# Two float32r pieces in place of three bf16 pieces for the scaled inputs of one attention stage

### Which function is being tuned?

```python
def _div_clamp_fp8(x, scale):
    y = jnp.clip(x.astype(jnp.float32) / scale, -FP8_MAX, FP8_MAX)
    y = y.astype(jnp.bfloat16).astype(jnp.float32)
    return _fp8_roundtrip(y)
def _fp8_linear_pertensor(x, wq, w_scale, in_scale):
    xq = _div_clamp_fp8(x, in_scale)
    return jnp.einsum('bsi,oi->bso', xq * in_scale, wq) * w_scale
...
ln_out = _ln(hidden_states, ln_w, ln_b)
q = _ln(_fp8_linear_pertensor(ln_out, wq, wq_scale, q_in_scale).reshape(b, s, g, hpg, d), qln_w, qln_b)
k = _ln(_fp8_linear_pertensor(ln_out, wk, wk_scale, k_in_scale).reshape(b, s, g, d), kln_w, kln_b)
v = _fp8_linear_pertensor(ln_out, wv, wv_scale, v_in_scale).reshape(b, s, g, d)
core = _gqa(q, k, v)
qx = _ln(_fp8_linear_pertensor(ln_out, wqx, wqx_scale, qx_in_scale).reshape(b, s, g, hpg, d), qxln_w, qxln_b)
kx, vx = jnp.split(jnp.einsum('bsi,oi->bso', cond, w_kv_x), 2, axis=-1)   # kx is normalised too
xout = _gqa(qx, kx, vx)
catq = _div_clamp_fp8(jnp.concatenate([core, xout], axis=-1), proj_smooth)
return jnp.einsum('bsi,oi->bso', catq, wproj) * (proj_in_scale * proj_w_scale)
```

### Which lines change?

The scaled inputs are kept as two float32r pieces (the rounded value, and the rest) and the weights wq, wqx, wk and wv as float32r, filled by the same casting DMAs as before. A product is four matmuls where it was six. One copy on ScalarE and one pair of subtractions on GpSimd remain of two and two for each sequence. To make room, some tiles share memory: `scaled` and `clipped` lie in `whole`, `xa` is `xn`, `pT` of the second attention lies in `wkv`, and `h` of the second feed-forward lies in its first weight.

```diff
-def stage_l1_xattn(nc, G, A, V):
+def stage_l1_xattn(nc, G, A, V, W):
...
-        pT = T.sb("pT", [P, 8, 2, D])
+        pT = W.wkv[:, :, :].rearrange("p c o -> p (c o)").rearrange("p (h c k) -> p h c k", h=8, c=2)
...
-        h = [T.sb(f"h{u}", [P, H1]) for u in range(2)]
+        h = [w[0][:, u * H1:(u + 1) * H1] for u in range(2)]
...
-        self.wq, self.wqx = T.sb("wq", [P, KC, S1], BF16), T.sb("wqx", [P, KC, S1], BF16)
-        self.wk, self.wv = T.sb("wk", [P, KC, S2], BF16), T.sb("wv", [P, KC, S2], BF16)
+        self.wq, self.wqx = T.sb("wq", [P, KC, S1], F32R), T.sb("wqx", [P, KC, S1], F32R)
+        self.wk, self.wv = T.sb("wk", [P, KC, S2], F32R), T.sb("wv", [P, KC, S2], F32R)
...
-        self.xa, self.xn = T.sb("xa", [P, D]), T.sb("xn", [P, D])
-        self.scaled, self.clipped = T.sb("scaled", [P, 4, D], BF16), T.sb("clipped", [P, 4, D], BF16)
+        self.xn = T.sb("xn", [P, D])
+        self.whole = T.sb("whole", [P, 4 * KC, P])
+        half = lambda j: self.whole[:, 4 * j:4 * j + 4, :].rearrange("p k t -> p (k t)").bitcast(BF16)\
+            .rearrange("p (j d) -> p j d", j=4)
+        self.scaled, self.clipped = half(0), half(1)
...
-        part = [T.sb(f"part{u}", [P, 3, 4 * KC, P], BF16) for u in range(2)]
+        part = [T.sb(f"part{u}", [P, 2, 4 * KC, P], F32R) for u in range(2)]
...
-                def take_first_part(b):
+                def keep_low_part(b):
                     pool.wait_ge(hi_ready, b + 1)
                     for j in range(0, 8, 4):
-                        nc.gpsimd.tensor_tensor(whole[:, j:j + 4, :], whole[:, j:j + 4, :], part[b % 2][:, 0, j:j + 4, :],
-                                                ALU.subtract).then_inc(rest_ready, 1)
-
-                def keep_last_part(b):
-                    pool.wait_ge(mid_ready, b + 1)
-                    for j in range(0, 8, 4):
-                        nc.gpsimd.tensor_tensor(part[b % 2][:, 2, j:j + 4, :], whole[:, j:j + 4, :],
-                                                part[b % 2][:, 1, j:j + 4, :], ALU.subtract).then_inc(parts_ready, 1)
+                        nc.gpsimd.tensor_tensor(part[b % 2][:, 1, j:j + 4, :], whole[:, j:j + 4, :],
+                                                part[b % 2][:, 0, j:j + 4, :], ALU.subtract).then_inc(parts_ready, 1)
...
-                def keep_middle_part(b):
-                    act.wait_ge(rest_ready, 2 * (b + 1))
-                    nc.scalar.copy(part[b % 2][:, 1, :, :], whole[:, :, :]).then_inc(mid_ready, 1)
...
                     return [(part[b % 2][:, r, source * KC + c, :], w[:, c, col:col + 512])
-                            for r in range(3) for c in range(KC)]
+                            for r in range(2) for c in range(KC)]
```

More of the change, by code:

```diff
@@ L18 @@
 BF16 = mybir.dt.bfloat16
+F32R = mybir.dt.float32r
 I32 = mybir.dt.int32
@@ L2640, in norm @@
         nc = self.nc
-        self.o.step(nc.vector.scalar_tensor_tensor(out=self.xa[:, :], in0=G.x[:, b, :], scalar=self.mv[:, 0:1],
+        wait(dve, self.scaled_ready, 2 * b)
+        self.o.step(nc.vector.scalar_tensor_tensor(out=self.xn[:, :], in0=G.x[:, b, :], scalar=self.mv[:, 0:1],
                                                    in1=W.lnw[:, :], op0=ALU.subtract, op1=ALU.mult))
         dve.wait_ge(self.x_rstd, b + 1)
-        wait(dve, self.scaled_ready, 2 * b)
-        nc.vector.scalar_tensor_tensor(out=self.xn[:, :], in0=self.xa[:, :], scalar=self.rstd[:, :], in1=W.lnb[:, :],
+        nc.vector.scalar_tensor_tensor(out=self.xn[:, :], in0=self.xn[:, :], scalar=self.rstd[:, :], in1=W.lnb[:, :],
                                        op0=ALU.mult, op1=ALU.add).then_inc(self.xn_ready, 1)
@@ L2681, in stage_l2_xattn @@
         xq = I.xq
-        whole = T.sb("whole", [P, 4 * KC, P])
-        part = [T.sb(f"part{u}", [P, 3, 4 * KC, P], BF16) for u in range(2)]
+        whole = I.whole
+        part = [T.sb(f"part{u}", [P, 2, 4 * KC, P], F32R) for u in range(2)]
         hstats = T.sb("hstats", [P, 2, 4, 6])
@@ L2706, in stage_l2_xattn @@
         xq_ready, x_turned = I.xq_ready, I.x_turned
-        whole_ready, hi_ready, rest_ready, mid_ready, parts_ready = (
-            T.sem("whole_ready"), T.sem("hi_ready"), T.sem("rest_ready"), T.sem("mid_ready"), T.sem("parts_ready"))
+        whole_ready, hi_ready, parts_ready = T.sem("whole_ready"), T.sem("hi_ready"), T.sem("parts_ready")
         kv_done, q_done, k_var, q_var, k_rstd, q_rstd, k_normed, q_normed = (
@@ L2804, in one @@
                         key_rstd(t)
-                    if b + 1 < B and i == 7:
-                        keep_last_part(b + 1)
                     if t < N and t % 2:
@@ L2818, in one @@
                         elif i == 5:
-                            take_first_part(b + 1)
+                            keep_low_part(b + 1)
                 pool.wait_ge(W.consts_made, W.CONSTS)
                 pool.wait_ge(W.rows_loaded, 16)
-                take_first_part(0)
-                keep_last_part(0)
+                keep_low_part(0)
                 pool.wait_ge(smooth_loaded, 16)
@@ L2945, in _, with keep_high_part @@
             def _(act):
-                def keep_first_part(b):
+                def keep_high_part(b):
                     act.wait_ge(whole_ready, b + 1)
@@ L3028, in one @@
                         if i == 5:
-                            keep_first_part(b + 1)
-                        elif i == 6:
-                            keep_middle_part(b + 1)
+                            keep_high_part(b + 1)
                 act.wait_ge(W.consts_made, W.CONSTS)
-                keep_first_part(0)
-                keep_middle_part(0)
+                keep_high_part(0)
                 steps(one)
@@ L3167, in stages_l1_l2_xattn @@
             V = TernaryWeights(nc, held)
-            stage_l1_xattn(nc, G, A, V)
+            stage_l1_xattn(nc, G, A, V, W)
             stage_l1_ffn(nc, G, A, W, V, I)
```

### Where does the old version spend its time?

One profiled execution on the slowest core, in us unless ns is written; L12 is line 12 of the kernel. 1 busy time (PEld: TensorE's weight loads), 2 busy tenths in 40 slices (PEclk: granted clock), 3 DMA queues, 4 the chain that ended last, 5 costly groups with the idle time before them and its releaser, 6 DMA issues. The chain is left out here.

```text
span 1885.4 us, 29601 instructions
## 1 busy us (share of the span) xinstructions
PE 1590.0 (84%) x9245; PEld 1122.1 (60%) x9326; DVE 1338.5 (71%) x3795; ACT 834.7 (44%) x2405; POOL 620.1 (33%) x750
## 2 busy tenths in 40 slices
PE   4898898695447999999897799998978999799984
PEld 3443344463224666666675688887854555788872
DVE  6799797798866888889887347566454333478876
ACT  3133454474534677667675233332331221344451
POOL 1300020675216788788784310111120001221000
PEclk9899999798668999999999899999989999899996
DMA  4255300200909100000000600000162222523200
GB/s 161 63 149 180 112 1 1 84 2 9 166 28 357 59 1 2 1 1 1 1 1 1 206 11 22 18 12 12 35 202 97 85 90 76 190 90 104 72 28 12
DMA packets 103592, 129.36 MB, mean 69 GB/s; under 512 B 14160, under 2 KB 89136, under 8 KB 99984
## 3 DMA queue, kind: packets, MB, share of 16 engines
q1 hardware_dynamic: 94448, 112.39, 18.5%
q0 software_dynamic: 8992, 15.08, 3.8%
HBM read 85.75 MB, written 46.94 MB: 70 GB/s over the span
## 5 line engine op out<-in xcount | busy, mean ns | idle before, releaser
L2464 PE MATMUL l2fa_psQ<-l2fa_xT,l2f_home 128*128 128x128 f32 x1024 | 123.8, 281 | 0.9 <-DMA l2f_home<-in_L2f_kvT 0.9
L2464 PEld LDWEIGHTS l2fa_psQ<-l2fa_xT,l2f_home 128*128 128x128 f32 x1024 | 120.7, 197 | 3.2 <-issue 1.6
L588 POOL TENSOR_TENSOR l0f_diag<-g_identb,l0f_mask 128x1024 bf16<-128x1024 bf16 x16 | 31.9, 2021 | 210.0 <-PE l0f_psA L879 191.6
L2961 ACT ACTIVATE l2x_probs<-l2x_psS,l2x_nmax 128x128 f32<-128x128 f32 x256 | 90.8, 376 | 15.0 <-DVE l2x_nmax L2880 14.9
L3247 POOL TENSOR_TENSOR route_rrms<-route_vrms,g_minus_half 128x1 f32<-128x1 f32 x8 | 5.7, 706 | 267.3 <-DVE route_vrms L3269 267.3
L2782 POOL TENSOR_TENSOR l2x_probs<-l2x_probs,l2x_rtotal 128x512 f32<-128x512 f32 x64 | 66.5, 1038 | 71.1 <-DVE l2x_rtotal L2886 71.1
L3832 POOL DMA_INDIRECT routed_rows<-rows,route_slot_of x32 | 31.4, 982 | 177.1 <-DMA rows<-moe_yg 168.4
L2791 POOL TENSOR_TENSOR l2x_vsm<-l2x_vraw,l2x_smooth_row 128x512 f32<-128x512 f32 x64 | 88.4, 1381 | 0.0
L3656 DVE COPY moe_xgT<-moe_psX 128x256 f32<-128x256 f32 x47 | 20.0, 425 | 92.7 <-PE moe_psX L3762 92.7
L3106 PEld LDWEIGHTS l2x_psS<-l2x_kT,l2x_qT 128*128 128x128 f32 x512 | 66.3, 191 | 23.9 <-issue 19.7
L1547 ACT ACTIVATE l2fa_probs<-l2fa_psS,l2fa_bias 128x128 f32<-128x128 f32 x128 | 45.2, 365 | 76.7 <-DVE l2fa_bias L1531 76.7
(11 more groups left out here) (564 smaller groups left out, 4643.9 us busy)
## 6 DMA issues: line engine op xcount, KB each, us to landing
rows<-l2x_zero SPq DMA_DIRECT2D x1, 18304.0 KB, 60.4
kT_ctx<-l0f_held SPq DMA_DIRECT2D x32, 256.0 KB, 3.5
v_ctx<-l0f_held SPq DMA_DIRECT2D x32, 256.0 KB, 3.6
l3a_kT<-kT_ctx SPq DMA_DIRECT2D x8, 1024.0 KB, 5.0
l3a_v<-v_ctx SPq DMA_DIRECT2D x8, 1024.0 KB, 5.9
l0f_wrow<-in_L_ffn_w SPq DMA_DIRECT2D x24, 256.0 KB, 2.9
moe_xg<-rows SPq DMA_DIRECT2D x47, 128.0 KB, 2.0
rows<-moe_yg SPq DMA_DIRECT2D x47, 128.0 KB, 1.7
```

The costliest lines, as they stand in the source:

```text
L2464: last = nc.tensor.matmul(psQ[bank][:, j, :], w[:, c, h * HD:(h + 1) * HD], xT[u][:, c, :], start=(c == 0), stop=(c == KC - 1))
L2961: last = nc.scalar.activation(probs[:, n % 2, j, :], psS[:, j, :], ACT.Exp, bias=nmax[:, n % 2, j:j + 1], scale=1.0, accum_out=total[:, n ...
```

### What were the times without the change?

| what | value |
|---|---|
| median time | 1890.98 us |
| the three executions timed | 1885.70, 1890.98, 1893.93 us |
| span of the profiled execution | 1885.4 us (its own time is not given apart; the lowest of the three, 1885.70, is nearest) |
| TensorE matmul busy | 1590.0 us (84%) |
| VectorE busy | 1338.5 us (71%) |
| ScalarE busy | 834.7 us (44%) |
| GpSimd busy | 620.1 us (33%) |
| this stage, 690 to 990 us: TensorE, VectorE, GpSimd, ScalarE busy | 278.8, 265.2, 242.3, 206.8 us of 300 |

### What happened to the run time?

Change in run time: -0.79%.

| | before | after |
|---|---|---|
| median time | 1890.98 us (5 executions, 1885.70 to 1893.93) | 1875.26 us (5 executions, 1870.51 to 1882.52) |
| ratio | 1 | 0.9921, 95% interval 0.9903 to 0.9940 |
| span of the profiled execution | 1885.4 us | 1873.4 us (its own time 1875.26) |
| the stage, its first instruction to the next stage's | 476.71 us | 463.22 us |
| of it before the first product | 9.52 us | 6.32 us |

The kernel is 15.7 us faster. The two profiled executions differ by 12.0 us: the stage gives 13.5, and the code around it, which does the same work, takes 1.5 us more. In the executions whose span is on record the span is 1.7 to 3.0 us shorter than the time, so the profile before fits the execution of 1887.40 us, not that of 1885.70.

A forecast was written before the change was run, and what follows sets the result against it. The prediction took TensorE to set the pace with VectorE close behind and becoming the limit. It summed 1891 - 25 (TensorE's gain) - 3.5 (before the first product) = 1862 us, with 1840 to 1882 us 8 times in 10.

The forecast's parts named there:

- TensorE sets the pace where the change acts, with VectorE close behind: From 690 to 990 us: matmuls busy 278.82 us of 300, VectorE 265.22; only what both give up shortens the stage.
- A float32r matmul costs what a bf16 one does, 0.215 us, so TensorE loses 41 us: In 96 query, key or value products: each falls to 0.86 us, 0.43 less, with float32r weight loads hidden.
- About 25 us of TensorE's gain reach the end: Over the 440 us with products: TensorE's 41 us gain is cut to about 25 us by VectorE and its waits.
- VectorE would become the limit: In the stage with products: VectorE keeps its work, has some 50 us idle over 440 us, and limits TensorE's gain.
- The work that GpSimd and ScalarE lose counts only at the start, 3.5 us: About 3.3 us less per sequence together, bare on the chain only before the first product, where 3.5 us goes.
- The wider casts and the shared tiles cost nothing: The wider casting DMAs and the shared tiles were priced at nothing.
- The other side, float32r at half the bf16 rate,: In 96 products: 1.72 us each, adding 41 us, about 1929 us; chance of slower by over 0.5% was 0.12.

### Why the forecast held, and which of its steps did not

In what follows a sequence is eight of the stage's 64 steps, from one scaling of the inputs on VectorE to the next, at a granted clock of 1.00. The long split is two copies on ScalarE and two pairs of subtractions on GpSimd for each sequence; the short one, that of the change, is one copy and one pair.

The main cause of the 15.7 us is that the change shortens two things at once: each product, from six matmuls to four, and the split of the inputs on ScalarE and GpSimd. Neither alone gave a gain clear of the noise. With a third of the matmuls left out of the kernel before, the ratio was 0.9983 (0.9965 to 1.0001); with the split shortened alone, 0.9989 (0.9971 to 1.0007); with both, still in bf16, 0.9915 (0.9889 to 0.9941), against 0.9921 for the change. With the long split put back into the changed kernel the ratio to the kernel before was 0.9991 (0.9976 to 1.0005). Float32r itself, the wider weights and the shared tiles gave nothing: the bf16 kernel with both parts took 1874.3 us, the changed one 1875.3.

Point by point:

- *TensorE sets the pace where the change acts, with VectorE close behind.* This step failed. TensorE was busy 93% of the 300 us looked at, yet with 41 us of its work taken out a sequence took 55.47 us where it had taken 55.36. Taking 21 us of work from VectorE in the same kernel, busy only 88%, gave 18.9 us: in the profiles some 10 by sequences that are each 1.25 us shorter, and 5.6 by stretches at half clock that did not come. No single engine was the limit: the step is a round trip in which TensorE multiplies, VectorE takes statistics, GpSimd the root, ScalarE or VectorE normalises, and TensorE turns the result.
- *A float32r matmul costs what a bf16 one does, 0.215 us, so TensorE loses 41 us.* The direction was right, the term mis-sized: a float32r matmul costs 0.255 us, a product falls by 0.27 us and not 0.43, and 96 products by 26 us. It hardly matters: the bf16 kernel with both parts, which has the cheaper matmuls, is as fast.
- *About 25 us of TensorE's gain reach the end.* Behind the first product the stage gave 10.3 us. Of these 0.85 lie in the first sequence, 3.5 in six sequences that are each 0.59 us shorter at full clock, 5.8 in stretches at half clock that the profiled execution before had and the one after had not, and 0.15 at the end (worked out from the starts of the scaling on VectorE). That VectorE would become the limit is borne out in part: with 21 us of work taken from it after the change, the kernel was 21.2 us faster. A part of that is an overlap with GpSimd that went away: it had cost VectorE 1.05 us in each sequence. The half clock stood nowhere in the forecast.
- *The work that GpSimd and ScalarE lose counts only at the start, 3.5 us.* At the start it was 3.20 us (the first product came 9.52 and then 6.32 us into the stage), close to the forecast. That it counts nowhere else was wrong: with four bf16 matmuls, the short split brings a sequence from 55.47 to 54.55 us.
- *The wider casts and the shared tiles cost nothing.* Borne out by the two kernels of 1874.3 and 1875.3 us, and by the code around the stage, which took 1410.3 us in the profile of the bf16 kernel, where nothing outside the stage is changed, and 1410.2 in that of the change.
- *The other side, float32r at half the bf16 rate,* did not come: 0.255 us where it would have been 0.43.

Forecast and outcome agree in sign, 15.7 us are a little over half of the 29 that were forecast, and 1875.26 us lie in the stated 1840 to 1882. That is in good part luck. The largest term, 25 us from TensorE's lost work, stood for a mechanism that alone gave 3.9 us, within the noise; what came in its place came by both cuts together and by the clock.

How two cuts that show nothing alone pay together can be read from the distances between successive turnings of queries on TensorE, over one sequence at full clock (each is the start of that group in the timeline less the one before):

```
before                     6.57 6.21 7.47 6.27 6.54 6.27 8.68 7.35
four matmuls, long split   6.14 7.09 7.47 6.30 6.53 6.29 8.30 7.35
six matmuls, short split   6.57 6.21 7.18 5.87 7.85 6.27 8.68 7.35
both, in bf16              6.14 7.10 6.53 6.30 6.53 6.30 8.30 7.35
the change                 6.23 7.09 6.54 6.37 6.53 6.36 8.32 7.34
```

Fewer matmuls shorten the first and seventh step by 0.43 and 0.38 us, about the 0.43 that a product of four bf16 matmuls saves, and lengthen the second by 0.88: there TensorE waits 1.07 us for queries which ScalarE normalises behind GpSimd's subtractions. The other five move by 0.03 or less. With the shorter products the short split takes 0.94 us from the third step. There the second copy on ScalarE, 1.06 us, had stood before the exponentials: they start 0.76 us after the turning of the queries with it, and 0.18 before it without.

With six matmuls the short split takes 0.29 and 0.40 us from the third and fourth step, and gives 1.31 back in the fifth. Of this 0.90 us are one VectorE instruction, the normalisation for the next sequence: it takes 1.39 us there and 0.48 in every other kernel that was profiled, because it starts 0.16 us after GpSimd's scaling of the values and runs beside it. That the short split alone gained nothing is thus in part an accident of this schedule, read from one trace; no run moves that instruction out of the way.

The half clock is the least certain part. In the profile before, the granted clock fell to 0.5 three times in the steady part, each time within about 1.1 us of the end of a wait of 2.0 to 2.5 us on TensorE. Two neighbouring stretches around one of these falls:

```profile
642.40:645.80 3.40, 1.35 (x12) 1.16 (x11) 3.26 (x17) 0.85 (x3) 1.75 (x3) 0.96 0.00 0
645.80:649.20 3.40, 3.40 (x13) 1.66 (x12) 3.33 (x9) 2.86 (x10) 2.24 (x2) 0.53 0.00 0
```

TensorE is busy 1.35 us of the first, and in the second the granted clock is 0.53. Between 595 and 1000 us the short split with six matmuls had five such falls, the long split with float32r three, the long split with four bf16 matmuls two, both parts in bf16 one, the change none, and the change with its products in halves of 256 columns one. Each of these kernels, and the one before, has six such long waits there. In the two kernels with six matmuls they are of 2.04 us or more, and 8 of the 12 went with a fall; in the five with four they are of 1.9 us, and 7 of 30 did. So in these profiles fewer matmuls go with a shorter wait and rarer falls, but the length of the wait alone does not decide, and with one profile for each kernel the 5.8 us are what these two executions show and no more. How much the clock can move is seen in other executions of the kernel before: 1882.69 us at a mean granted clock of 0.934, 1895.34 at 0.927.

### What carries over to other kernels?

A high busy share (93% here) does not make an engine the limit of a stage that is a round trip over four engines in fixed order: taking 41 us from it gave 3.9, within the noise, and taking 21 us from one at 88% gave 18.9, part of it by the clock. Before a cut is priced, look whether the engine arrives early or late at each step of one period; where two chains meet, a cut of one can show nothing, so try both together before either is given up. When a cut gives nothing, compare the length of each instruction with the kernel before: one that now runs beside another engine's can eat it, as 0.90 us did here. And when a change carries a new data type with a restructuring, make the restructuring alone in the old type: here it gave all of the gain.

### What did the runs show of the hardware?

- A float32r matmul of 512 columns takes 0.255 us at full clock, a bf16 one 0.215, an fp32 one 0.86. In halves of 256 columns it takes 0.129 us, so the surplus goes with the columns: 0.50 ns for each in place of 0.42. Its weight load is recorded at 190 ns where the bf16 one is at 98, without showing as a cost of its own in that comparison.
- Splitting costs little more with float32r results: ScalarE's copy of 128x1024 takes 1.04 us into either type, GpSimd's subtraction of 128x512 takes 1.27 us into float32r and 1.16 into bf16.
- VectorE's bf16 sum of 128x1024 takes 0.69 us alone and 1.74 when GpSimd scales the values at the same time (1.29 us from 804.07). An fp32 instruction of 128x256 took 1.39 us in the same way where it takes 0.48 alone. The sum, in the kernel after:

```profile
559.67 0.69 DVE L2668 TENSOR_TENSOR l2i_raised<-l2i_whole,l2i_magic 128x1024 bf16<-128x1024 bf16 x1
...
804.07 1.29 POOL L2788 TENSOR_TENSOR l2x_vsm<-l2x_vraw,l2x_smooth_row 128x512 f32<-128x512 f32 x1
804.16 1.74 DVE L2668 TENSOR_TENSOR l2i_raised<-l2i_whole,l2i_magic 128x1024 bf16<-128x1024 bf16 x1
```

The Trainium skill, page "Advanced Engine Details and Errata", section "Mode Summary", says that VectorE's second port to SBUF is shared with GpSimd, and that GpSimd's instructions and VectorE's two-port ones block each other. These rows agree with a block, of 1.05 us once a sequence; that the sum is a two-port one the trace does not say.
